# Six of eight probability tiles of the last batch turned by TensorE instead of VectorE and DMA

**Profiler page.** One profiled execution on the slowest core, in us unless ns is written; L12 is line 12 of the kernel. 1 busy time (PEld: TensorE's weight loads), 2 busy tenths in 40 slices (PEclk: granted clock), 3 DMA queues, 4 the chain that ended last, 5 costly groups with the idle time before them and its releaser, 6 DMA issues.

```text
span 377.6 us, 7815 instructions
## 1 busy us (share of the span) xinstructions
PE 363.1 (96%) x2554; PEld 343.5 (91%) x2554; DVE 303.2 (80%) x726; ACT 286.4 (76%) x766; POOL 243.1 (64%) x418
## 2 busy tenths in 40 slices
PE   7799879999999999999999999999999999999993
PEld 6689769999999999999999998999999999999992
DVE  4798557799788988799797988799887988677656
ACT  5996568787868788787877788687887869577764
POOL 5251446767587675858577765867677673657784
PEclk9999989999999999999999999999999999999999
DMA  7417976479965989579983999579994898386612
GB/s 222 155 36 255 226 229 178 135 262 283 249 203 168 240 250 271 166 238 240 258 289 101 271 265 246 183 221 229 273 272 120 273 259 217 113 232 190 158 57 84
DMA packets 57131, 78.49 MB, mean 208 GB/s; under 512 B 9476, under 2 KB 47748, under 8 KB 56196
## 3 DMA queue, kind: packets, MB, share of 16 engines
q1 hardware_dynamic: 51776, 63.06, 57.5%
q10 hardware_dynamic: 5316, 14.94, 15.7%
HBM read 39.71 MB, written 38.27 MB: 207 GB/s over the span
## 4 chain that ended last, share of the span: by engine, by line
PE 91%; DMA 3%; ACT 3%; DVE 1%; issue 1%; POOL 1%; ACTq 0%; POOLq 0%; DVEq 0%
PE bank L1093 61%; PE score L1093 25%; DMA x_turn<-x_kept 2%; PE bank L1241 2%; PE score L1195 1%; DMA p_turn<-in_L_attn_Wq_dram 1%; ACT xn L666 1%; PE bank L1148 0%; ACTq L816 0%; ACT f_junk L841 0%; POOL f_rstd L548 0%; DVE xT_lo L1022 0%; DVE xT_lo L868 0%; ACT L684 0%; PE score L1134 0%
## 5 line engine op out<-in xcount | busy, mean ns | idle before, releaser
L594 POOL TENSOR_TENSOR pT_lo<-p_turn,pT_hi 128x128 fp32r<-128x128 f32 (+3 forms) x64 | 91.3, 1440 | 22.5 <-ACT pT_hi L769 21.7
L1093 PE MATMUL bank<-v_hi,pT_lo 128*128 128x258 f32 x288 | 81.7, 284 | 1.1 <-POOL pT_lo L594 1.1
L1093 PE MATMUL bank<-v_lo,pT_hi 128*128 128x258 f32 x288 | 81.2, 282 | 0.0
L1093 PE MATMUL bank<-v_hi,pT_hi 128*128 128x258 f32 x288 | 81.0, 281 | 0.0
L548 POOL TENSOR_TENSOR o_rstd<-o_ss,minus_half 128x1 f32<-128x1 f32 x64 | 39.0, 615 | 52.0 <-ACT o_junk L824 51.9
L1093 PE MATMUL score<-xT_hi,g_lo 128*128 128x384 f32 (+4 forms) x176 | 62.9, 357 | 0.0
L762 ACT ACTIVATE probs<-neg_scores,neg_max 128x128 f32<-128x128 f32 (+3 forms) x64 | 49.2, 772 | 17.5 <-DVE neg_max L989 12.5
L1093 PE MATMUL score<-xT_hi,g_hi 128*128 128x384 f32 (+4 forms) x176 | 61.1, 347 | 0.0
L1093 PE MATMUL score<-xT_lo,g_hi 128*128 128x384 f32 (+4 forms) x176 | 60.9, 346 | 0.0
L989 DVE CUSTOM_DVE_ANT_0 neg_scores<-score,mask 128x128 f32<-128x128 f32 (+3 forms) x64 | 47.6, 743 | 14.8 <-PE score L1195 9.0
L1093 PEld LDWEIGHTS bank<-v_hi,pT_lo 128*128 128x128 f32 x288 | 54.3, 188 | 2.1 <-DVE y L1039 1.3
(11 more groups left out here) (116 smaller groups left out, 1003.6 us busy)
## 6 DMA issues: line engine op xcount, KB each, us to landing
x_sb<-in_L_attn_x_dram SPq DMA_DIRECT2D x32, 256.0 KB, 3.6
out_dram<-f_sb SPq DMA_DIRECT2D x31, 256.0 KB, 4.5
p_kept<-p_turn SPq DMA_DIRECT2D x8, 960.0 KB, 5.8
p_turn<-p_kept SPq DMA_DIRECT2D x32, 240.0 KB, 4.3
x_kept<-x_turn ACTq DMA_DIRECT2D x7, 1024.0 KB, 5.0
x_turn<-x_kept ACTq DMA_DIRECT2D x28, 256.0 KB, 5.9
p_kept<-p_turn SPq DMA_DIRECT2D x8, 704.0 KB, 3.3
p_turn<-p_kept SPq DMA_DIRECT2D x32, 176.0 KB, 5.6
```

The lines of the kernel that those rows point to most:

```text
L594: nc.gpsimd.tensor_tensor(p_half(pT_lo, b, n), p_quads(n), p_half(pT_hi, b, n).bitcast(f32), ALU.subtract).then_inc(p_lo_ready, 1)
L1093: last = nc.tensor.matmul(dst, l, r, start=(i == 0), stop=(i == len(passes) - 1))
```

**Timings so far.**

| | before |
|---|---|
| median of 3 runs | 379.37 us |
| profiled execution's own time | 379.37 us |
| its span | 377.6 us |
| PE, PEld busy | 363.1, 343.5 us |
| DVE, ACT, POOL busy | 303.2, 286.4, 243.1 us |
| granted TensorE clock, mean | 0.995 |
| DMA moved | 78.49 MB |
| last PE turn before the last batch's own, last matmul of O7 | 317.7 us, about 366.4 us |

**Reference program.**

```python
x = x + _layernorm(attn(_layernorm(x), Wq, Wk, Wv, Wo))     # causal, scale 256 ** -0.5
x = x + _layernorm(_layernorm(x) @ W[idx] + b[idx])         # idx: one of 8, by gumbel argmax
...
q, k, v = x @ Wq, x @ Wk, x @ Wv
scores = jnp.where(causal_mask, -max, q @ k^T)
out = softmax(scores * dim_k ** -0.5) @ v @ Wo
```

**Modification.** Only the lists of the last batch change, and one wait. In it the tiles 0, 1, 2, 3, 6 and 7 go by `T` (25 blocks of 128x128 on TensorE, in 8 banks' worth of jobs: 1, 2, 3, 4, 4+3 and 4+4 blocks), so their `Q` on VectorE, `P` on GpSimd and ScalarE and their three trips through DRAM go. Tiles 4 and 5 stay as they were. The other turns of all five lists are put in another order, at the end of the batch too.

```diff
-    PE_LAST = """S0 S1 S2 S3 G2' G3' O6' S4 S5 Y2' S6 O7' S7 F0' Y3' V0 V1 F1' O0 O1 V2 F2' F3' O2 O3 Y0 O4 V3 Y1 O5 F0
-        O6 Y2 O7 F1 F2 Y3 Y4 F3 F4"""
-    ACT_LAST = """G0' O4' G1' N0' X2' X3' E0 N1' P6' O5' G2' P7' G3' E1 E2 E3 E4 J0' E5 Y2' O6' P0 E6 P1 O7' J1' N2' N3'
-        E7 Y3' V0 P2 P3 V1 F0' O0 O1 P4 V2 F1' F2' P5 O2 O3 Y0 F3' N0 O4 P6 V3 P7 O5 Y1 N1 N2 O6 F0 Y2
-        N3 O7 F1 Y3 Y4 F2 N4 F3 F4"""
-    DVE_LAST = """R4' M0 M1 X2' Q0 X3' N1' M2 G2' G3' Q1 Q2 M3 M4 R5' Q3 Q4 M5 Q5 M6 Q6 R6' Y2' R7' M7 F0' Q7 V0 Y3' V1
-        F1' Z0' R0 R1 F2' V2 Z1' F3' R2 R3 Y0 Z2' R4 V3 Y1 F0 R5 Z3' R6 Y2 Z0 F1 R7 F2 Y3 Y4 Z1 F3 Z2 F4
+    PE_LAST = """S0 S1 S2 T0 G2' S3 G3' O6' T1 T2 Y2' S4 O7' F0' S5 V0 T3 S6 F1' O0 S7 O1 V1 Y3' V2 F2' F3' O2 O3 Y0 V3
+        O4 T6 O5 F0 T7 O6 Y1 Y2 O7 F1 Y3 F2 Y4 F3 F4"""
+    ACT_LAST = """G0' X2' G1' O4' X3' O5' E0 P6' P7' G2' T0 E1 E2 G3' O6' E3 J0' T1 N0' Y2' E4 T2 N1' N2' O7' F0' J1' N3'
+        E5 T3 V0 O0 F1' O1 V1 Y3' N0 V2 E6 P4 F2' P5 O2 F3' Y0 O3 E7 V3 O4 T6 O5 T7 F0 O6 Y1 N1 N2 N3 Y2
+        O7 Y3 F1 Y4 N4 F2 F3 F4"""
+    DVE_LAST = """X2' M0 R4' X3' R5' M1 M2 T0 G2' M3 N1' G3' R6' T1 M4 Y2' T2 Q4 F0' R7' M5 Q5 V0 T3 F1' M6 Z0' M7 R0 R1
+        V1 Y3' F2' V2 F3' Z1' R2 Y0 R3 V3 Z2' R4 Z3' T6 R5 F0 T7 Z0 R6 Y1 Y2 F1 R7 Y3 F2 Y4 Z1 F3 F4 Z2
         Z3 Z4"""
-    POOL_LAST = """C4' P6' C5' P7' N0' J0' N1' C6' C7' P0 J1' N2' P1 N3' P2 P3 U0' C0 C1 P4 U1' C2 P5 C3 U2' N0 C4 P6 C5 P7
-        U3' C6 U0 N1 C7 N2 N3 U1 U2 N4 U3 U4"""
-    SP_LAST = """Y1' P0 Q0 P1 J1' P2 Q1 Q2 P3 Z0' Q3 Z1' Z2' Z3' Z0 Z1 Z2 Z3 Z4"""
+    POOL_LAST = """C4' C5' P6' P7' C6' J0' N0' N1' C7' J1' U0' N2' C0 U1' C1 N3' P4 C2 P5 C3 U2' U3' C4 C5 N0 U0 C6 N1 N2
+        N3 C7 U1 N4 U2 U3 U4"""
+    SP_LAST = """Y1' J1' P2 Q2 Z0' Z1' Z2' Z3' Z0 Z1 Z2 Z3 Z4"""
...
-                        dve.wait_ge(x_turned, min(b.count(NP, n + 1), NP * (B - 1)))
+                        dve.wait_ge(x_turned, b.count(NP, n + 1))
```

**Outcome.** Slower: a run takes 0.59% more time than it did.

The changed kernel takes 380.81 us (median of 13 runs), the one before, timed beside it, 378.30 us (13 runs). The ratio is 1.0059, 95% interval 1.0035 to 1.0084: slower by 2.2 us (1.3 to 3.2, the ratio on 378.3 us); the two medians lie 2.5 us apart. The profiled execution took 380.77 us, its span is 379.0 us.

A forecast was written before the change was run, and what follows sets the result against it. The prediction took TensorE to bound the kernel where the change acts. Its terms summed as 379.4 + 2.9 + 0.5 - 1.2 = 381.6 us; it forecast 381.5 us, range 379.4 to 383.8 us.

The forecast's parts named there:

- TensorE bounds the kernel: Last batch, until about 368 us: the chain of waits stays on TensorE, 102 matmuls in 11.95 us with no hole.
- The removed work is worth nothing: Last batch: VectorE turns, GpSimd subtractions and DRAM trips that go were off the path; their removal alone gives nothing.
- 2.9 us for the transposes: Ahead of the last attention product: 25 blocks at about 0.088 us plus 8 groups at 0.09 us add 2.9 us.
- 0.5 us of new waits: Eight more jobs through the same four banks, and first transposes close behind their scores, add 0.5 us of waits.
- 1.2 us from the new order at the end: After TensorE's packed part: last y_rstd goes ahead of an f_rstd, so the last store's multiply comes about 1.2 us earlier.
- The way to the other side: Some 450 fp32r matmuls, 5 ns less each under less traffic, give back 2.2 us; with shorter tail, no new wait: 378.5 us.

**Why the prediction was right on the time, and where two of its terms missed.**

**The main cause.** TensorE has no free time in the last batch until the last attention product, and the change gives it 25 transposes of 128x128 there. They took 2.74 us of the chain of waits (0.11 us each), and the stretch from the batch's first score to the end of its last attention product grew from 48.48 to 51.35 us. With those 25 transposes alone put into the kernel before, the same stretch took 51.24 us and the kernel 381.49 us against 378.07 us. With the transposes of the changed kernel doubled it took 54.11 us, and the kernel 384.36 us. The measured 2.2 us (1.3 to 3.2) is this cost less a little at the end; how much that little is, the timed runs cannot tell (below).

**TensorE bounds the kernel: right.** The sign that counted was not the 96% busy share alone but the starts: one matmul of 258 columns each 0.120 us without a hole, and no wait of TensorE on a probability tile late in the batch.

**The removed work is worth nothing: right.** Three DRAM trips, six VectorE turns and six GpSimd subtractions went (GpSimd 7.4 us less busy). A kernel that kept all of them and only added the transposes needed 51.24 us for the stretch, the changed one 51.35 us. Less the transposes' own time that is 48.5 and 48.6 us, and 48.48 us before the change. No kernel was run that only drops the old work.

**2.9 us for the transposes: right in sum, wrong in its parts.** It was split into 0.088 us a block and 0.09 us a group. Twice the blocks in the same groups cost 2.76 us more, so a block is 0.110 us and 25 of them 2.75 us; a group adds next to nothing (the rest of 2.87 us is 0.12 us over 8 groups, 0.015 us each). The split had been read from four transposes and the late start of the second matmul after them; that lateness was the rest of the transposes' own cost. That the sum came out is partly luck: two wrong parts made up for each other at this ratio of blocks to groups, and for 25 more blocks in the same groups the split gave 2.2 us where 2.76 us were measured.

The Trainium skill, "TensorE: Matmul & The Clock Gate", Part 4: PE-mode transpose, calls this the only path that does a full 128x128 transpose in one shot, with the output in PSUM and a VectorE copy out of it after. The trace agrees on the copy: the turned tiles are read from a bank by ScalarE and VectorE, which were busy 286.8 and 304.1 us against 286.4 and 303.2 us, about as long as the old way kept them. The same section gives about 275 ns as the length of one 128x128 bf16 transpose in a kernel. The trace of the changed kernel agrees for these f32 ones (ns of one, min/median/max):

```profile
L1212 PE MATMUL bank<-ident,probs x25: 271/273/276, 318.7 to 361.5; 128*128 128x128 f32 x25
```

But each starts while the ones before it still run: in a burst the starts are 0.109 us apart, and that distance, not the 0.273 us, is what a transpose costs here.

**0.5 us of new waits: missed.** The prediction added this for eight more jobs through the same four banks and for transposes close behind their scores. None came. The trace has no wait of TensorE in that stretch, and not even twice the transposes in the same banks made one.

**1.2 us from the new order at the end: missed, too large.** The last normalisation factor of y (y_rstd) was to be made ahead of an f_rstd on GpSimd, and the last multiply and the end of the kernel to come 1.2 us earlier with it. Its first step was right: the last y_rstd came 1.12 us earlier relative to TensorE. The last multiply came 0.93 us earlier, as the last f_rstd now stands behind two others on GpSimd (three in 2.01 us). The span ended only 0.26 us earlier, because the last three stores are now issued within 1.5 us: the last one was issued 0.6 us after its data was there, behind one whose issue took 1.032 us. With the first of the three cut to 8 of 128 rows, the time from the last multiply to the end went back from 2.95 to 2.25 us; in two other kernels with this end and all stores whole, where no issue was that long, it was 2.5 us. So the order is worth 0.3 to 0.7 us in the traces. Put alone into the kernel before, it gave 378.15 us against 378.07 us, a ratio of 1.0002 (0.9981 to 1.0023), which excludes 1.2 us and cannot tell 0.3 us from nothing.

The two misses have opposite signs, and that they nearly cancel is luck: with no waits and 0.3 to 0.7 us given back at the end, as traced, the sum is 2.9 less that = +2.2 to +2.6 us, beside the +2.2 us forecast and the +2.2 us measured. The forecast of 381.5 us also stood on 379.37 us for the kernel before, the median of three runs; over 13 runs it is 378.30 us. On that base the same +2.2 us gives 380.5 us, 0.3 us below the 380.81 us measured.

**The way to the other side, less DMA and GpSimd traffic making the matmuls faster, did not come.** The prediction gave this 2.2 us, from products with W that started every 0.118 us at one place and every 0.113 us at another. The same stretch of both kernels in the table of windows (core busy us, last columns granted clock, DMA share, GB/s), before, then after:

```profile
330.00:340.00 10.00, 10.00 (x65) 9.28 (x64) 7.29 (x12) 7.11 (x20) 5.59 (x9) 1.00 0.81 227
```

```profile
330.00:340.00 10.00, 10.00 (x72) 9.78 (x72) 5.80 (x10) 7.19 (x24) 4.23 (x7) 1.00 0.05 19
```

The DMA share fell from 0.81 to 0.05 there. (The counts of a window differ by the width of the matmuls in it.) The matmuls of 258 columns kept their pace under less traffic: 24 in 2.87 us from 333.35 us before, at a share of 0.69, and 24 in 2.87 us from 328.26 us after, at 0.16, 0.120 us both. The two paces of the products with W are not traffic either. One window of each kernel with such products alone, before, then after:

```profile
348.90:350.15 1.25, 1.25 (x13) 1.25 (x12) 0.99 (x3) 0.30 (x3) 0.87 (x2) 1.00 1.07 264
```

```profile
369.41:370.79 1.38, 1.38 (x15) 1.38 (x13) 1.26 (x4) 0.74 (x3) 0.38 (x1) 1.00 0.00 0
```

In the first, at a DMA share of 1.07 in the table and with GpSimd busy 0.87 of 1.25 us, 11 starts took 1.25 us, 0.114 us each; in the second, at a share of 0.00 and with GpSimd busy 0.38 of 1.38 us, they are 0.118 us apart from the second on (369.61 to 370.79 us). What sets the two paces stays open.

**What to carry to other kernels.**

Work moved onto the engine whose starts show no hole costs its full time, as the 2.74 us did here, whatever it takes off the others; look at the interval between starts, and at whether the moved data was ever waited for. Price a burst by the chain of waits over several lengths of it, not by one gap behind it. At the end of a kernel, bringing the last compute forward pays only in part if it makes the last stores follow each other.

**What the runs showed of the hardware.**

- f32 transposes of 128x128 with the identity start 0.109 to 0.110 us apart in bursts of 2 to 16, at a granted clock of 1.00, nearly as far apart as matmuls of 256 columns (0.113 to 0.118 us); one lasts 0.273 us.
- At the end of the kernel, issuing a store took 0.35 to 0.37 us when alone and 0.43 to 0.47 us for the last two of three whole ones in a row; once it took 1.03 us, and the next store waited for it.
- The last batch's first score, ahead of which TensorE's list is the same in all kernels, started between 316.24 and 318.94 us in six profiled executions (one of each kernel), a spread as large as the effect studied; only the stretches inside one trace could be compared.
